# A graph network on one core: the node update leaves the dense stage for two later stages

**Trace summary.** The page is one execution under the profiler, slowest core; times in us unless marked ns, Lnnn a source line. Parts: engine busy times, 40 slices in busy tenths (PEclk is TensorE's granted clock), DMA queues, the critical chain, the costliest instruction groups (busy, mean ns, idle before and its releaser), DMA issues. The chain is left out here.

```text
span 5885.5 us, 93426 instructions
## 1 busy us (share of the span) xinstructions
PE 3844.9 (65%) x23789; PEld 3065.4 (52%) x24052; DVE 3943.5 (67%) x12964; ACT 2210.7 (38%) x4329; POOL 4045.8 (69%) x3644
## 2 busy tenths in 40 slices
PE   5888888888885777761333320001999979888886
PEld 4666666666665667751333320001999975444443
DVE  5777777777776778876777764446766656666654
ACT  3444444444443555541222210000656643333332
POOL 4766666666665888856888837773656547777776
PEclk9999999999998888875555555555999989999998
DMA  3444444444443444433444425552556643333332
GB/s 122 156 153 158 147 151 151 153 150 148 150 159 108 135 136 135 140 107 101 149 146 146 153 92 158 155 158 86 180 171 183 183 145 98 94 94 97 94 94 64
DMA packets 521562, 794.18 MB, mean 135 GB/s; under 512 B 97195, under 2 KB 251325, under 8 KB 521308
## 3 DMA queue, kind: packets, MB, share of 16 engines
q1 hardware_dynamic: 420524, 637.27, 32.8%
q0 software_dynamic: 100800, 154.29, 9.5%
HBM read 371.40 MB, written 427.98 MB: 136 GB/s over the span
## 5 line engine op out<-in xcount | busy, mean ns | idle before, releaser
L1606 POOL TENSOR_TENSOR c_z<-c_sd,c_al 128x512 f32<-128x512 f32 x392 | 437.7, 1149 | 342.8 <-DVEq L1704 209.5
L825 POOL DMA_INDIRECT a_src<-in_x,k_src_i x392 | 562.5, 1435 | 158.3 <-issue 111.7
L466 POOL DMA_INDIRECT d_xd<-in_x,k_dst_i x392 | 375.0, 957 | 388.1 <-DMA slot_x<-d_xd 244.4
L825 POOL DMA_INDIRECT a_src<-table,k_gsrc_i x392 | 536.4, 1368 | 123.0 <-issue 108.8
L1876 POOL DMA_INDIRECT out_rows<-e_fin,k_first_i x392 | 387.1, 988 | 128.8 <-issue 117.9
L1369 POOL DMA_INDIRECT w_src<-table,k_gsrc_i x392 | 393.3, 1003 | 119.5 <-issue 119.5
L471 POOL DMA_INDIRECT node_row<-k_slot_i,k_scat_i x392 | 387.3, 988 | 119.6 <-issue 119.6
L916 PE MATMUL a_pO<-k_ident,a_r 128*128 128x128 f32 x392 | 107.6, 430 | 551.2 <-ACT a_r L979 530.9
L1869 POOL DMA_INDIRECT e_src<-table,k_gsrc_i x392 | 381.6, 974 | 119.5 <-issue 118.6
L477 POOL DMA_INDIRECT k_gsrc_i<-node_row,k_src_i x392 | 374.1, 954 | 119.5 <-issue 119.5
L1628 PE MATMUL c_pm<-k_W,c_zT 128*128 128x128 f32 x3136 | 420.4, 278 | 0.0
(11 more groups left out here) (401 smaller groups left out, 11703.7 us busy)
## 6 DMA issues: line engine op xcount, KB each, us to landing
table<-d_r SPq DMA_DIRECT2D x196, 288.0 KB
table<-a_r SPq DMA_DIRECT2D x98, 576.0 KB, 4.6
slot_state<-a_o SPq DMA_DIRECT2D x98, 544.0 KB, 2.9
d_x<-in_x SPq DMA_DIRECT2D x200, 256.0 KB, 3.7
table<-d_x SPq DMA_DIRECT2D x196, 256.0 KB
out_rows<-d_fin SPq DMA_DIRECT2D x196, 256.0 KB
slot_x<-d_xd SPq DMA_DIRECT2D x98, 256.0 KB
a_dst<-slot_x SPq DMA_DIRECT2D x49, 512.0 KB, 5.6
```

The source lines that it names most:

```text
L466: g.indirect_dma_start(xd[i][:, t, :], None, A["x"][:, :], bass.IndirectOffsetOnAxis(ap=K["dst_i"][:, n * G + t:n * G + t + 1], axis=0)).t ...
L825: g.indirect_dma_start(S[i][:, t, :], None, rows[:, :], bass.IndirectOffsetOnAxis(ap=idx[:, col:col + 1], axis=0)).then_inc(arrived[i][b], 16)
L1606: nc.gpsimd.tensor_tensor(z[b][t][:, :, :], sd[i][:, t, :].unsqueeze(1).to_broadcast([P, H, P]), al[b][:, t, :].unsqueeze(2).to_broadcast( ...
```

**Timings so far.**

| stretch, us | stage | PE | DVE | ACT | POOL | granted clock | DMA share |
|---|---|---|---|---|---|---|---|
| 900 to 1200 | dense | 251.54 | 219.38 | 136.71 | 190.77 | 0.93 | 0.45 |
| 2200 to 2300 | attention 1 | 77.83 | 82.40 | 56.13 | 85.36 | 0.85 | 0.45 |
| 2900 to 3100 | attention 2 | 67.84 | 145.35 | 51.80 | 169.73 | 0.50 | 0.46 |
| 3700 to 3800 | weighing | 0.00 | 40.95 | 0.00 | 76.71 | 0.50 | 0.54 |
| 4300 to 4500 | combination | 189.02 | 134.06 | 126.99 | 121.13 | 0.98 | 0.60 |

**Computes.**

```python
def gat_conv(x, src, dst, n, W, att_src, att_dst, bias, concat):
    xp = (x @ W).reshape(n, H, C)
    a_src = einsum('nhc,hc->nh', xp, att_src); a_dst = einsum('nhc,hc->nh', xp, att_dst)
    e = leaky_relu(a_src[src] + a_dst[dst], 0.2)
    m = segment_max(e, dst); ex = exp(e - m[dst]); s = segment_sum(ex, dst)
    out = segment_sum(xp[src] * (ex / s[dst])[:, :, None], dst)
    return (out.reshape(n, H * C) if concat else out.mean(axis=1)) + bias
h = relu(gat_conv(x, ...W1...)); h = relu(gat_conv(h, ...W2...)); g = gat_conv(h, ...W3...)
x1 = layernorm(x + g)                                    # edges and self loops
msg = relu(concat(x1[src], x1[dst], w) @ W1 + b1) @ W2 + b2
agg = where(deg > 0, segment_max(msg, dst), 0)
out = layernorm(x1 + relu(concat(x1, agg) @ U1 + c1) @ U2 + c2)
```

**Change tried.**

- The node update (turn x1, times U1, times U2, residual, layer norm, store) leaves the dense stage. Layer 2 takes two groups a lap, 98 groups in all, and the weighing one group a step, the other 98. Both load x1 from `table_4` and normalise on ScalarE, with coefficients from VectorE; before, VectorE normalised.
- Dense stores a copy of x with rows of 132 words (`x_and_row`). The spare words are zeroed, and the map is scattered into the first of them. Layer 1 gathers its source rows from the copy, and the map's word comes with them; the 392 reads of the map are gone. The numbering for layer 3 moves behind layer 1.
- Dense loads two rounds ahead into two sets of buffers and is reordered; TensorE has its products with W3 one half round later. The destination rows are gathered and stored in blocks of eight columns, before the writes of the map.
- In the weighing the difference is written over the own rows, and a load waits for the store of its buffer.

```diff
-        T["map"] = nc.dram_tensor("node_row", [NP, 1], I32, kind=TABLE_KIND).ap()
+        T["xm_flat"] = nc.dram_tensor("x_and_row", [NP * XM, 1], FP32, kind=TABLE_KIND).ap()
+        T["xm"] = T["xm_flat"].rearrange("(n c) a -> n (c a)", c=XM)
...
-        dense(nc, A, K, T, out)
-        number_rows(nc, K)
+        dense(nc, A, K, T)
         for layer in (1, 2):
-            attend(nc, A, K, T, layer)
+            attend(nc, A, K, T, out, layer)
+            if layer == 1:
+                number_rows(nc, K)
             seam_attend(nc, K, T, layer)
             hold_logits(nc, K, T, layer + 1)
-        weigh_edges(nc, K, T)
+        weigh_edges(nc, A, K, T, out)
...
                     for col in range(n * MG, (n + 1) * MG):
-                        g.indirect_dma_start(T["map"][:, :], bass.IndirectOffsetOnAxis(ap=K["scat_i"][:, col:col + 1], axis=0),
-                                             K["slot_i"][:, col:col + 1], None, bounds_check=NP - 1,
+                        g.indirect_dma_start(T["xm_flat"][:, :], bass.IndirectOffsetOnAxis(ap=K["mapped_i"][:, col:col + 1], axis=0),
+                                             K["slot"][:, col:col + 1], None, bounds_check=NP * XM - 1,
                                              oob_is_err=False).then_inc(sent[n % 2], 16)
 
-                def read_map(n):
-                    for col in range(n * MG, (n + 1) * MG):
-                        g.indirect_dma_start(K["gsrc_i"][:, col:col + 1], None, T["map"][:, :],
-                                             bass.IndirectOffsetOnAxis(ap=K["src_i"][:, col:col + 1], axis=0)).then_inc(fetched, 16)
-
-                for n in range(EG):
+                for n in range(COLS // MG):
                     gather_dst(n)
-                    if n < ITERS:
-                        write_map(n)
-                        continue
-                    if n == ITERS:
-                        for i in range(2):
-                            g.wait_ge(sent[i], len(range(i, ITERS, 2)) * 16 * MG)
-                    read_map(n - ITERS)
-                g.indirect_dma_start(K["tail_row_i"][:, :], None, T["map"][:, :],
-                                     bass.IndirectOffsetOnAxis(ap=K["dst_i"][:, COLS - 1:COLS], axis=0)).then_inc(tailed, 16)
-                g.wait_ge(tailed, 16)
-                g.wait_ge(fetched, COLS * 16)
+                g.wait_ge(zeroed, 16)
+                for n in range(COLS // MG):
+                    write_map(n)
+                for i in two:
+                    g.wait_ge(sent[i], len(range(i, COLS // MG, 2)) * 16 * MG)
...
+                def put_xm(i, it, c, u, n):
+                    sp.wait_ge(x_in[c][i], u * 16 + 16)
+                    sp.sem_inc(sp_tick, 1)
+                    sp.dma_start(xm_rows[bass.ds(it * DLANES + i, 1), :, :, 0:P].rearrange("a p t c -> (a p) t c"),
+                                 x[c][i][:, :, :]).then_inc(xm_stored[c][i], 16)
...
+                sp.wait_ge(cleared, 1)
+                sp.dma_start(T["xm"].rearrange("(p n) c -> p n c", p=P)[:, :, P:XM], zero[:, :, :]).then_inc(zeroed, 16)
...
-                def turn_x1(i, it, n):
-                    pe.wait_ge(x1_done, n)
-                    for t in range(G):
-                        ins = nc.tensor.transpose(pa[i][:, t * P:(t + 1) * P], x1[i][:, t, :], K["ident"][:, :])
-                    ins.then_inc(pe_s[5], 1)
-
-                def times_u1(i, it, n):
-                    pe.wait_ge(ev[5], n)
-                    nc.tensor.matmul(pb[i][:, :], K["U1a"][:, :], fb[i][:, :], start=True, stop=True).then_inc(pe_s[6], 1)
-
-                def times_u2(i, it, n):
-                    pe.wait_ge(ev[6], n)
-                    add_bias(nc, K, pa[i], "c2")
-                    for t in range(G):
-                        ins = nc.tensor.matmul(pa[i][:, t * P:(t + 1) * P], fa[i][:, t * P:(t + 1) * P], K["U2"][:, :],
-                                               start=False, stop=(t == G - 1))
-                    ins.then_inc(pe_s[7], 1)
+                    ins.then_inc(rows3, 1)
...
 
                 def half(front, f, back, b, p):
                     run(turn_x, front, f)
+                    run(turn_h2, back, b)
                     run(times_w1, front, f)
+                    run(times_w3, back, b)
                     run(times_w2, front, f)
-                    run(turn_h2, front, f)
-                    run(turn_x1, back, b)
-                    run(times_w3, front, f)
-                    run(times_u1, back, b)
-                    run(times_u2, back, b)
 
...
-                def add_x1(i, it, n):
-                    v.wait_ge(pe_s[7], n)
-                    nc.vector.tensor_tensor(y[i][:, :, :], pa[i][:, :].rearrange("p (t c) -> p t c", t=G), x1[i][:, :, :], ALU.add)
-                    v.drain().then_inc(ev[7], 1)
-
-                def moments2(i, it, n):
-                    layer_norm_moments(nc, v, y[i], stats[i], aggr[i], G)
-                    v.sem_inc(var2, 1)
-
-                def norm2(i, it, n):
-                    v.wait_ge(fin_free, n)
-                    v.wait_ge(root2, n)
-                    layer_norm_apply(nc, v, y[i], fin[i], aggr[i], rstd[i], G)
-                    v.drain().then_inc(fin_done, 1)
-
                 def half(front, f, back, b, p):
-                    run(norm1, back, b)
-                    run(norm2, front, p)
-                    run(add_x, front, f)
-                    run(add_x1, back, b)
-                    run(moments1, front, f)
-                    run(moments2, back, b)
-
-                v.sem_inc(ev[7], DLANES)
+                    run(add_x, back, b)
+                    run(norm, front, p)
+                    run(moments, back, b)
...
                             if own_layer:
-                                rows, idx = A["x"], K["src_i"]
+                                rows, idx = T["xm"], K["src_i"]
...
+                def load_x1(n, k, j, u):
+                    i = k % LAP
+                    if later(n, LAP):
+                        sp.wait_ge(fin_stored[i][u], turns(j, k, LAP) * 16)
+                        sp.sem_inc(sp_tick, 1)
+                    sp.dma_start(Y[i][u][:, :, :].rearrange("p t c -> p (t c)"),
+                                 x1_rows[bass.ds(n * 2 + u, 1), :, :].rearrange("a p c -> (a p) c")).then_inc(y_in[i][u], 16)
+
+                def store_fin(n, k, j, u):
+                    i = k % LAP
+                    sp.wait_ge(fin_done, n * 2 + (u + 1))
+                    sp.sem_inc(sp_tick, 1)
+                    sp.dma_start(out_rows[bass.ds(n * 2 + u, 1), :, :].rearrange("a p c -> (a p) c"),
+                                 Y[i][u][:, :, :].rearrange("p t c -> p (t c)")).then_inc(fin_stored[i][u], 16)
+
                 def slot(j, k):
                     at_lap(inputs, j, k)
+                    if not own_layer:
+                        for u in two:
+                            at_lap(lambda n, k, j: load_x1(n, k, j, u), j, k)
                     at_lap(store_states, j, k, 4)
-                    at_lap(store_rows, j, k, 6)
+                    at_lap(store_rows, j, k, 6 if own_layer else 4)
+                    if not own_layer:
+                        for u in two:
+                            at_lap(lambda n, k, j: store_fin(n, k, j, u), j, k, 3)
...
+                def turn_x1(n, k, j, u):
+                    i = k % LAP
+                    pe.wait_ge(y_in[i][u], turns(j, k, LAP) * 16 + 16)
+                    if later(n, 1):
+                        pe.wait_ge(y_read, n * 2 + (u - 1))
+                    for t in range(G):
+                        ins = nc.tensor.transpose(pB[u][:, 0, t * P:(t + 1) * P], Y[i][u][:, t, :], K["ident"][:, :])
+                    ins.then_inc(turned_x, 1)
+
+                def times_u1(n, k, j, u):
+                    pe.wait_ge(took_x, n * 2 + (u + 1))
+                    nc.tensor.matmul(pB[u][:, 1, :], K["U1a"][:, :], xT[u][:, :], start=True, stop=True).then_inc(upd, 1)
+
+                def times_u2(n, k, j, u):
+                    pe.wait_ge(took_u, n * 2 + (u + 1))
+                    add_bias(nc, K, pB[u][:, 0, :], "c2")
+                    for t in range(G):
+                        ins = nc.tensor.matmul(pB[u][:, 0, t * P:(t + 1) * P], uT[u][:, t * P:(t + 1) * P], K["U2"][:, :],
+                                               start=False, stop=(t == G - 1))
+                    ins.then_inc(last_mm, 1)
...
+                    for u in two:
+                        at_lap(lambda n, k, j: turn_x1(n, k, j, u), j, k)
+                    at_lap(lambda n, k, j: turn_out(n, k, j, 0), j, k, 2)
+                    at_lap(lambda n, k, j: multiply(n, k, j, 1), j, k, 3)
+                    for u in two:
+                        at_lap(lambda n, k, j: times_u1(n, k, j, u), j, k)
+                    at_lap(lambda n, k, j: turn_out(n, k, j, 1), j, k, 2)
+                    at_lap(lambda n, k, j: multiply(n, k, j, 0), j, k, 2)
```

(254 more changed lines are left out.)

249 lines of the change are left out of this document (137 added, 112 removed).

**Effect.** Change in run time: +4.7%.

The changed kernel takes 6,159.18 us (median of 4 runs, 6,140.04 to 6,173.19) against 5,885.06 us: ratio 1.0466, 95% interval 1.0438 to 1.0495. It is 4.7% slower. The profiled execution has a span of 6,138.3 us.

| stage | before, us | after, us | difference |
|---|---|---|---|
| dense, up to the start of layer 1 | 1,759.7 | 1,220.2 | -539.5 |
| attention 1 | 820.3 | 813.5 | -6.8 |
| attention 2 | 785.1 | 1,514.2 | +729.1 |
| weighing | 581.2 | 659.8 | +78.6 |
| combination | 733.0 | 718.3 | -14.7 |

The account below looks back on a forecast made before the run. TensorE's work was taken to bound the dense stage, and VectorE to become the limit in attention 2. Sum: 5,888 - 530 (dense) + 172 (attention 2) + 60 (weighing) + 35 (chains, wider rows) = 5,625 us, range 5,500 to 5,770.

Parts of the forecast that it names:

- TensorE sets the pace of the dense stage: Dense stage: TensorE's own work limits; about a third of it leaves, so the loop falls from about 1,750 towards 1,150 us.
- 580 of 600 us: Dense stage: the sums of TensorE's matmul groups come to about 580 us in 600 us.
- Clearing 100,352 spare cells of 16 bytes is a risk: Dense stage: zeroing and 512-byte copies raise DMA share from 0.45 to 0.8 or more; loop put at about 1,220 us.
- The 530 us: Dense stage: forecast gain, with the loop of about 1,750 us put at about 1,220 us.
- In the weighing one group fits into VectorE's wait for gathered rows: Weighing: one group adds 3.1 us against 2.5 us of waiting a step; 0.6 us a step, 60 us in 98 steps.
- In attention 2 VectorE has 2.8 us of room: Attention 2: VectorE waits 2.8 us a lap for GpSimd; two groups add 6.3 us, so 3.5 us a lap, 172 us.
- 35 us for longer chains through TensorE: Later stages and layer 1: 35 us added for longer chains through TensorE at low clock and wider layer 1 rows.
- The way to the other side: Rival: DMA queues saturate, dense loop near 1,600 us; VectorE's new waits cost 350 us later; about 6,090 us, slower 0.05.

**Why the prediction was wrong.**

The forecast was 5,625 us, with a chance of 0.92 for faster; the kernel took 6,159 us against 5,885 us.

The main cause of the measured outcome is a ring of waits in attention 2. The stage went from 785.1 to 1,514.2 us, 729.1 us more, which is more than the 539.5 us that the dense stage gave. Each engine works through a fixed slot of pieces in every lap. TensorE begins its slot with turning x1 into a PSUM bank that VectorE frees only with the last pieces of its own slot (adding x1 to the update of the lap before, the residual). ScalarE needs that turn early in its slot and, working in order, does nothing behind it before. VectorE in its next slot needs a root that ScalarE takes at the start of its own next slot, and VectorE's sums stand behind that root. So a stretch of VectorE of 12.4 us, 1.9 us of TensorE and a stretch of ScalarE of 16.3 us (with waits for TensorE in it) run one after the other: about 30.6 us a lap, where 15.4 us were before. With the turn put into the other bank of the pair, and all work kept, the laps took 20.8 us, the stage 1,044.6 us and the kernel 5,719.7 us, 0.971 of the kernel before. With only VectorE's residual put ahead of its sums, it took 5,726.9 us, and with coefficients and normalisation one lap later 5,786.6 us (one run each). Without the square root and so without the two table loads, but with the ring, it took 6,128.2 us. Of the 729.1 us the order made 469.6; the other 259.5 us stayed with the ring gone, and the kernel that had only these was faster than before.

Point by point:

- *TensorE sets the pace of the dense stage, and a third of its work leaves; 530 us are gained.* Right: 539.5 us, and TensorE's busy time in the stage fell by about as much, from 1,439.3 to 888.3 us. The forecast's 580 of 600 us added up matmuls that overlap in time, though; the engine was busy for 251.54 of 300 us. After the change, from 600 to 1200 us, TensorE was busy for 520.1 us at a DMA share of 0.80, so that no new limit has clearly taken its place. Of the 80 us that it was idle there, 60.9 were a wait for ScalarE, which itself waited 249.3 us for SyncE's word that an old row store had landed:

```profile
ACT d_r L625 <- SPq L526: 249.3, 62, 8.0
```

- *Clearing 100,352 spare cells of 16 bytes is a risk.* It cost a standstill of 121.1 us at the start of the dense stage, and of 146.2 to 148.4 us in the four experiments: its small packets moved 11 to 15 GB/s and the first row stores waited behind them. The wait in 61 to 200 us after the change:

```profile
ACT d_r L625 <- SPq L526: 121.1, 1, 121.1
```

  The 530 us had room for it, so the sum did not suffer. The difference of 25 to 27 us is most of the 34 to 38 us by which the dense stages of the experiments were longer than that of the changed kernel; why the stall differed stays open.

- *In the weighing one group fits into VectorE's wait for gathered rows, 60 us are added.* Right in kind: 78.6 us, 0.8 us a step instead of 0.6, with the granted clock up from 0.50 to about 0.8; the wait of 143.5 us in 57 steps was used up.

- *In attention 2 VectorE has 2.8 us of room, two groups add 6.3 us, the lap grows by 3.5 us and the stage by 172 us.* This step failed. It sums VectorE's busy time and takes for granted that the engines keep overlapping; the lap grew from 15.4 to 30.55 us, because the waits closed a ring through three engines. With the ring cut the stage was 259.5 us longer than before, so the term was also undersized, by 87 us. The trace of that run shows two costs that it left out. The coefficients' second operation took 0.88 us on average instead of 0.16 us, twice a lap, held by GpSimd's product: 1.4 us a lap, 70 us in 49 laps. And VectorE stood for 48 us in all behind nine jumps back of its loop; why is open. Together they are more than the 87 us, so that the rest of the estimate was somewhat high.

- *35 us for longer chains through TensorE.* This was the only term for dependences, and no row gave it. The ring alone cost 469.6 us, the difference between the two forms of the stage (1,514.2 and 1,044.6 us).

- *The way to the other side named saturated queues and 350 us of new waits in both later stages, 6,090 us.* It was near in time by luck: a dense loop of 1,600 us did not happen, the two later stages cost 807.7 us and not 350, and the cause was no order of VectorE alone. The chance of 0.05 for slower was far too low: the waits of one lap had not been followed from engine to engine.

**What to carry to other kernels.**

Before work is moved into a stage with slack, follow one lap through the new waits: if an engine's first piece needs another's last piece of the lap before, and the answer comes back through a third in-order engine, the lap is the sum of their stretches between these points, however idle each is. A scratch bank with a wait for its last reader is such an edge; give the early piece a bank whose last reader is long done, or put that reader early in its slot. In a profile the sign is a stage in which no engine is busy for more than about half and the largest waits name each other in a circle.

**What the runs showed of the hardware.**

- GpSimd and VectorE hold each other up. With the turn in the other bank, VectorE's 128x4 operation started 0.35 us behind GpSimd's 1.96 us product and took 1.64 us, to end within 0.03 us of it. With the ring, where GpSimd's product started 0.07 us behind one of VectorE's, it took 3.57 us:

```profile
3039.79 1.87 DVE L1121 TENSOR_TENSOR a_msg<-a_src,a_wt 128x1024 f32<-128x1024 f32 x1
3039.86 3.57 POOL L811 TENSOR_TENSOR a_o<-a_dst,a_wt 128x1024 f32<-128x1024 f32 x1 [13.08 <-ACT a_wt L998]
```

  The Trainium skill, page "SBUF — State Buffer", section "Who interferes with whom", says that the pair of ports that the two share is an exclusive lock when a VectorE operation reads two SBUF inputs while GpSimd reads SBUF; the trace agrees.
- A table load of ScalarE is 1.28 us. Two loads left out made a lap 1.36 us shorter, about one of them; in the lap shown the second, from 3007.26 us, runs beside VectorE's coefficients. The Trainium skill, page "ScalarE: Activation LUTs", section "What ACT_TABLE_LOAD costs", gives 2.66 us for every switch, a drain of 1.38 us included; no such drain shows here, where the load starts 0.02 us after the last activation's end and the root 0.01 us after the load.
- From 120 to 180 us after the start the DMA engines moved 47,597 packets of 16 bytes, at 11 to 15 GB/s, and TensorE, VectorE, ScalarE and GpSimd had no busy time.
- TensorE's granted clock in attention 2 (2900 to 3100 us) was 0.50 before, with TensorE busy for 67.84 us, and 0.62 with the ring, with 83.07 us; these are means over the two levels that the records show, 0.50 and 1.00 (1.2 and 2.4 GHz). In the weighing it was 0.50 with an idle TensorE, and 0.82 after the change (3900 to 4100 us), with 110.82 us. The combination, whose own work is unchanged, took 14.7 us less; its clock was 0.97 before and 0.98 after, and the cause is open.
